# An attention kernel on eight cores: probabilities as the stationary operand of the value product

## The chip, the cores and the metric

One Trainium2 chip (trn2), all eight cores. Each core computes 256 of the 2048 rows of the output and receives the whole input, with its own rows first; the cores don't talk to each other. The metric is the device time in microseconds of the slowest core. Engines: TensorE (PE, weight loads PEld), VectorE (DVE), ScalarE (ACT), GpSimd (POOL) and SyncE (SP), which only issues DMAs here.

## The reference, cut to what matters

```python
x = L0_attn_z                                              # 1 x 2048 x 128
x = x + 0.5 * ffn(layernorm(x), w_gate, w_up, w_down)       # silu(gate) * up
x = x + attn(layernorm(x), ...)
x = x + 0.5 * ffn(layernorm(x), w_gate, w_up, w_down)

# attn: 16 heads of 64 columns, over all 2048 tokens
q = z @ wq @ fcq_w + fcq_b;  k = z @ wk @ fck_w + fck_b;  v = z @ wv @ fcv_w + fcv_b
scores = einsum('bihd,bjhd->bhij', q, k) / sqrt(64)
attn = softmax(scores, axis=-1)
out = einsum('bhij,bjhd->bihd', attn, v).reshape(b, n, 1024) @ fco_w + fco_b
```

## The kernel before, in words

All of it is one program with an instruction list for each engine; semaphores tie the lists together. It has three parts: a prologue (first feed-forward part, norms, folded weights, keys and queries), the attention loop, and an end (third norm and second feed-forward part on the core's 256 rows).

**Folding.** The keys of all heads are one matrix of 64 columns, since the heads' weights are folded into the queries (MH), and the values too: the heads' value and output weights are folded into GG. So the keys KK and the values TT are shared by all heads. Both are split in f16: a rounded part and the remainder. TT[:, tile, part, :] holds for each of the 16 tiles of 128 tokens 64 rounded values and 64 remainders.

**Blocks and steps.** Two heads times 256 rows make a block of QB = 512 query columns; there are BLOCKS = 8. A step takes KPS = 2 tiles of 128 keys, so SPB = 8 steps make a block and STEPS = 64 the loop. In step t:

- TensorE makes the scores of two tiles, transposed (128 keys x 512 queries each), by two matmuls per tile (L1333 and L1334; the second, of 66 rows, adds the queries' remainders and the shift that stands in for the row maximum), into one of two pairs of PSUM banks, S[t % 2].
- ScalarE (probabilities, L754) takes the exponential of the 1024 columns twice: rounded to f16 into the ring Ph (L763, 6 places) and in f32 into Pf (L773, 2 places).
- GpSimd (remainder, L561) subtracts the two into the f16 ring Pl (L569).
- TensorE multiplies with the values held stationary. products_hi (L1380) is one matmul of 512 columns per tile, stationary TT (rounded values and remainders, 128 columns), moving Ph, into the bank UB. products_lo_and_sums makes four column-tiled matmuls per tile side by side, each 32 stationary columns: two with the rounded values and moving Pl (L1404) into UB, and two with a matrix of ones, moving Ph and Pl (L1407), into SUMB. So UB holds values x queries, and SUMB the sums of the probabilities.

At a block's end ScalarE copies UB to U (copy_products, L776) and VectorE SUMB to sums (copy_sums, L1044); SP moves the sums to moved_sums by four DMAs (move_sums, L494). The job "out" multiplies U by GG (L1362), four f32 matmuls, and VectorE scales them by the inverted sums and adds them to X (add_products, L994).

**Maxima.** The softmax's shift must be known before a block's scores. So TensorE makes the scores of later blocks a second time, in rounded parts alone and as queries x keys: 16 units of 128 x 512 a block (score_tile, L1136), and VectorE reduces each to its maximum (L887). These "max" jobs and the "out" jobs take turns in two banks (job_banks); a job waits until the one two before it is freed. 26 units (AHEAD) are made before the loop. Where two units follow each other directly, TensorE makes them as two row-tiled halves of 64 rows that run side by side (half_tile, L1141); K_below is a copy of the keys for that, made by DMA. When a block's maxima are complete, VectorE sums them up in three stages (shift_stage, L851), GpSimd splits the shift in two f16 parts (split_shifts, L632) at a fixed place between two remainders, and four DMAs of SP (move_shifts, L485) put them into QL, where L1333 of the block's first step waits for them.

**The order of the work.** It is written out by hand. DOUBLE_CYCLES gives TensorE's loop: four steps of scores (t to t + 3), interleaved with the high products of t - 2 to t + 1, then the remainders and sums of the same four steps; UNIT_SLOTS says between which of them the maxima stand, and the output product stands at the end. VectorE follows the same slots. GpSimd's list is the remainders in order, with split_shifts and left_of_queries (the last query remainder, at LATE_STEP = 11) between them. In the last steps (SHARED, from step 52) VectorE takes half of every remainder (lo_share, L1032), and in every second of them also the rounding (ROUNDED_LATE, L1038), so that ScalarE makes only one exponential there. The last step's remainder is VectorE's alone. Then come the outputs of the last block, matmuls that only keep TensorE busy (keep_warm, L1414), and the end (AFTER).

## Time and profile before

| | us |
|---|---|
| median of 3 runs | 234.93 (234.3 to 235.86) |
| profiled execution: span of the slowest core (core 1); no other time of it is given | 231.7 |
| spans of the eight cores in it | 230.7 to 231.7 |
| granted clock of TensorE, mean of each core | 0.999 to 1.000 |
| TensorE busy | 215.7 (93%) |
| ScalarE busy | 180.8 (78%) |
| GpSimd busy | 169.2 (73%) |
| VectorE busy | 157.3 (68%) |

The profile is of one execution. Busy time is the union of an engine's instructions. A matmul's duration in it contains the way through the array, so durations of successive matmuls overlap; the pace of TensorE is read from the distance between starts. The third column of a group is what the engine idled before it and what ended that.

### The profile page before, as it was taken

To read this page: it belongs to the slowest core of one execution; us is meant where nothing else is said; L and a number is where in the kernel's file an instruction comes from. 1 tells how busy PE (TensorE), PEld (TensorE's weight loads), DVE (VectorE), ACT (ScalarE), POOL (GpSimd) and SP (SyncE) were. 2 spreads that over 40 slices of the span, in tenths; PEclk is the share of its full clock that TensorE was granted. 3 is DMA by queue.
4 is the path that set the end of the run, shared out by engine and by line. 5 is a ranking of instruction groups with operands and counts; after the bars stand their busy time and mean duration, and the time that the engine had idled before them with its cause. 6 is when DMAs were issued, how large, how long until landed. Compare 5 with 4: busy or idle time off the path is not lost.

```text
span 231.7 us, 4400 instructions; the slowest of 8 cores (230.7 to 231.7 us)
## 1 busy us (share of the span) xinstructions
PE 215.7 (93%) x1544; PEld 112.2 (48%) x1544; DVE 157.3 (68%) x364; ACT 180.8 (78%) x247; POOL 169.2 (73%) x157
## 2 busy tenths in 40 slices
PE   7789899999899989999999999999999999999774
PEld 7757467657533333443453453353345334434463
DVE  2389985999876837676864955856685456767552
ACT  3189869888889788789969969978996997888301
POOL 6436485271969987999889898898988987875210
DMA  5880000122100000000000000000000000000000
GB/s 138 218 178 4 0 3 3 34 57 59 24 14 0 0 3 1 0 0 4 1 0 3 1 0 3 0 5 2 0 2 3 0 1 0 3 2 3 0 0 23
DMA packets 15239, 4.59 MB, mean 20 GB/s; under 512 B 9241, under 2 KB 15026, under 8 KB 15218
## 3 DMA queue, kind: packets, MB, share of 16 engines
q1 hardware_dynamic: 14274, 3.73, 8.4%
q10 hardware_dynamic: 944, 0.59, 0.9%
q8 instruction: 12, 0.20, 0.4%
q14 instruction: 9, 0.07, 0.1%
HBM read 3.09 MB, written 0.13 MB: 14 GB/s over the span
## 4 chain that ended last, share of the span: by engine, by line
PE 50%; POOL 14%; DVE 11%; ACT 8%; issue 8%; DMA 5%; SPq 2%; POOLq 0%; DVEq 0%; ACTq 0%
POOL Pl L569 13%; PE banks L1404 8%; PE banks L1333 5%; DVE pm L887 5%; PE banks L1334 5%; PE banks L1380 4%; PE banks L1139 4%; PE banks L1132 4%; ACT work L773 4%; PE banks L1212 4%; DMA X<-in_z 3%; PE banks L1111 3%; PE banks L1362 2%; ACT Ph L763 2%; PE banks L1147 2%
## 5 line engine op out<-in xcount | busy, mean ns | idle before, releaser
L569 POOL TENSOR_TENSOR Pl<-work,Ph 128x1024 f16<-128x1024 f32 (+1 forms) x63 | 126.0, 2024 | 18.0 <-ACT work L773 13.6
L887 DVE TENSOR_REDUCE pm<-banks 128x1 f32<-128x512 f32 x128 | 83.1, 686 | 32.5 <-PE banks L1147 20.9
L763 ACT ACTIVATE Ph<-banks,scales 128x1024 f16<-128x1024 f32 x59 | 66.6, 1130 | 15.7 <-PE banks L1334 15.7
L773 ACT ACTIVATE work<-banks,scales 128x1024 f32<-128x1024 f32 x63 | 71.3, 1132 | 4.6 <-POOL Pl L569 2.9
L1333 PE MATMUL banks<-QQ,KK 128*128 128x512 f16 x128 | 48.7, 381 | 4.3 <-DMA QL<-shift_parts 1.6
L1334 PE MATMUL banks<-QL,K 66*128 66x512 f16 x128 | 48.6, 380 | 0.0
L1380 PE MATMUL banks<-Ph,TT 128*128 128x512 f16 x128 | 37.2, 378 | 0.3 <-DVE Ph L1038 0.3
L1139 PE MATMUL banks<-KK,QQ 128*128 128x512 f16 x90 | 32.9, 380 | 1.2 <-DVE pm L887 0.5
L1404 PE MATMUL banks<-Pl,TT 128*32 128x512 f16 x256 | 31.0, 381 | 0.6 <-POOL Pl L569 0.6
L1407 PE MATMUL banks<-Ph,ones 128*32 128x512 f16 x128 | 30.9, 381 | 0.0
L1407 PE MATMUL banks<-Pl,ones 128*32 128x512 f16 x128 | 30.9, 381 | 0.0
L1333 PEld LDWEIGHTS banks<-QQ,KK 128*128 128x128 f16 x128 | 12.6, 98 | 24.4 <-ACT work L773 7.1
L1380 PEld LDWEIGHTS banks<-Ph,TT 128*128 128x128 f16 x128 | 12.4, 97 | 15.0 <-ACT work L770 0.7
L1404 PEld LDWEIGHTS banks<-Pl,TT 128*32 128x32 f16 x256 | 11.2, 96 | 15.9 <-issue 4.4
L1334 PEld LDWEIGHTS banks<-QL,K 66*128 66x128 f16 x128 | 12.5, 98 | 11.3
L1139 PEld LDWEIGHTS banks<-KK,QQ 128*128 128x128 f16 x90 | 8.9, 100 | 16.6 <-DVE pm L887 8.3
L999 DVE SCALAR_TENSOR_TENSOR X<-banks,rsum,X 128x128 f32<-128x128 f32 x32 | 9.8, 346 | 10.5 <-PE banks L1362 10.2
L1414 PE MATMUL banks<-ident 128*128 128x128 f32 x90 | 13.6, 308 | 1.5 <-POOL ident L518 1.5
L1414 PEld LDWEIGHTS banks<-ident 128*128 128x128 f32 x90 | 12.6, 221 | 2.0 <-POOL ident L518 1.5
L817 DVE BATCH_NORM_STATS2 stats<-X 128x6 f32<-128x128 f32 x34 | 7.4, 279 | 7.2 <-DMA X<-in_z 7.2
L1041 DVE TENSOR_TENSOR Pl<-work,Ph 128x512 f16<-128x512 f32 x11 | 8.7, 794 | 5.0 <-ACT work L773 4.8
L1407 PEld LDWEIGHTS banks<-Ph,ones 128*32 128x32 f16 x128 | 10.8, 96 | 0.0
(169 smaller groups left out, 305.9 us busy)
## 6 DMA issues: line engine op xcount, KB each, us to landing
X<-in_z SPq DMA_DIRECT2D x4, 256.0 KB, 7.7
fo_u<-in_fco_w SPq DMA_DIRECT2D x1, 512.0 KB
QQ<-QQ SPq DMA_DIRECT2D x16, 32.0 KB, 1.9
QL<-shift_parts SPq DMA_DIRECT2D x28, 0.5 KB, 2.1
moved_sums<-fo_u SPq DMA_DIRECT2D x28, 1.0 KB, 2.0
fq<-in_fcq_w SPq DMA_DIRECT2D x1, 256.0 KB, 3.9
fk<-in_fck_w SPq DMA_DIRECT2D x1, 256.0 KB, 4.6
fv<-in_fcv_w SPq DMA_DIRECT2D x1, 256.0 KB, 5.2
```

Of the source, the lines that this page charges most:

```text
L569: nc.gpsimd.tensor_tensor(Pl[:, t % RING, part], Pf[:, t % 2, part], Ph[:, t % RING, part], ALU.subtract).then_inc(lo_ready, 1)
L763: nc.scalar.activation(Ph[:, t % RING, :].rearrange("p (k q) -> p k q", k=KPS), scores, ACT.Exp, scale=scales[:, 2:3])
L773: nc.scalar.activation(Pf[:, t % 2, :].rearrange("p (k q) -> p k q", k=KPS), scores, ACT.Exp, scale=scales[:, 2:3]).then_inc(exp_done, 1)
L887: return nc.vector.reduce_max(pm[:, block_ % 2, tile, chunk:chunk + 1], full, AXX)
L999: last = nc.vector.scalar_tensor_tensor(X[:, u, :], full[:, P * q:P * (q + 1)], rsum[:, q:q + 1], X[:, u, :], ALU.mult, ALU.add)
L1139: return nc.tensor.matmul(full, every(QQ, QB * block_ + first_of(tile)), KK[:, tokens(chunk)], start=True, stop=True)
L1333: nc.tensor.matmul(S[t % 2][:, k, :], KK[:, keys], QQ[:, tokens(g)], start=True, stop=False)
L1334: last = nc.tensor.matmul(S[t % 2][:, k, :], K1[0:SCORE_ROWS, keys], QL[0:SCORE_ROWS, tokens(g)], start=False, stop=True)
L1380: nc.tensor.matmul(UB, TT[:, KPS * js + k, :, :].rearrange("p a d -> p (a d)"), Ph[:, s % RING, QB * k:QB * (k + 1)], start=js == 0 and k ...
L1404: nc.tensor.matmul(UB[rows, :], TT[:, KPS * js + k, 0, rows], lo, start=False, stop=final, skip_group_check=True)
L1407: last = nc.tensor.matmul(SUMB[32 * n:32 * (n + 1), :], ones16[:, :], part, start=first, stop=final)
L1414: nc.tensor.matmul(bank[:, 0:P], ident[:, :], ident[:, :], start=True, stop=True)
```

## The change

- The value product is turned round: for each step, each of its two key tiles and each quarter q of the 512 queries, the 128 x 128 block of probabilities is the stationary operand, and the values stream. Three matmuls: Ph with 64 rounded values and a column of ones (65 columns), Ph with the 64 remainders (64 columns), Pl with the 65 columns again. All go to one bank, products[:, q, 0:65], with queries on the partitions; column 64 collects the sum of the probabilities. TT becomes 128 values and remainders, the ones, and one column of padding per tile.
- Products trail the scores by LAG = 4 steps, and remainders no longer come in bunches of four steps. TensorE's loop goes step by step: half of the scores, a maximum, the other half, (a second maximum where three are due), half of the products, the last maximum, the other half. All maxima are whole; half_tile and K_below go.
- At a block's end VectorE (normalise_products) inverts the four sums per partition and multiplies the products into U (128 x 256). A new job "turn" transposes U twice on TensorE, VectorE copies the result to UT, and a step later "out" makes two f32 matmuls with GG of half the former width (two heads' rows stand one below the other), which VectorE adds to X in one instruction. copy_products, copy_sums, move_sums, row_sums and add_products go.
- The shift is split by VectorE in two further stages of shift_stage, from a PSUM place in the former SUMB; split_shifts on GpSimd goes. The move to QL by DMA stays.
- G is made in two steps of four matmuls (128 rows, fvT with zeros outside the head's half) in place of four; GpSimd sets fvT to zero at the start.

```diff
-CYCLES = STEPS // 2
-CPB = SPB // 2
 RING = 6
+LAG = 4
+SUM_COLUMN = 2 * DK
+VALUE_STRIDE = 2 * DK + 2
-UNITS_PER_CYCLE = 4
+UNITS_PER_STEP = 2
-SHIFT_STAGES = 3
+SHIFT_STAGES = 5
+def units_before(step):
+    steps = step - EARLY
+    return min(AHEAD + UNITS_PER_STEP * steps + min(steps, CATCH_UP), BLOCKS * UNITS)
+def block_before(step):
+    g, j = divmod(step - LAG - 1, SPB)
+    return g if j == SPB - 1 and g >= 0 else None
...
+    fill(nc.gpsimd.memset(fvT[:, :, :, :], 0.0), 9)
...
@@ shift_stage @@
+                elif stage == 3:
+                    if g >= 2:
+                        dve.wait_ge(shift_written, SHIFT_MOVES * (g - 1))
+                    done = nc.vector.tensor_scalar(shift_parts[:, 0, :], shift, 1.0 / SHIFT_UNIT, None, ALU.mult)
+                elif stage == 4:
+                    done = nc.vector.scalar_tensor_tensor(shift_parts[:, 1, :], shift, 1.0 / SHIFT_UNIT,
+                                                          shift_parts[:, 0, :], ALU.mult, ALU.subtract)
...
+            def normalise_products(g):
+                dve.wait_ge(product_done, SPB * (g + 1))
+                if g >= 1:
+                    dve.wait_ge(job_free, JOB_INDEX["turn", g - 1] + 1)
+                nc.vector.reciprocal(rsum[:, :], products[:, :, DK]).then_inc(sums_inverted, 1)
+                dve.wait_ge(sums_inverted, g + 1)
+                nc.vector.tensor_tensor(U.rearrange("p s a d -> p a s d"), products[:, :, 0:DK].rearrange(
+                    "p (a s) d -> p a s d", a=2), rsum[:, :].rearrange("p (a s) -> p a s", a=2).unsqueeze(3).to_broadcast(
+                        [P, 2, 2, DK]), ALU.mult).then_inc(u_normalised, 1)
...
@@ VectorE's loop @@
+            for t in range(EARLY, STEPS):
+                if turned_at(t) is not None:
+                    normalise_products(turned_at(t))
+                if t - 2 in SHARED:
+                    lo_share(t - 2)
+                for unit in units_of(t):
+                    unit_job(unit)
+                if turned_at(t) is not None:
+                    job("turn", turned_at(t))
+                if out_at(t) is not None:
+                    job("out", out_at(t))
...
@@ TensorE @@
+            def products_may_begin(s):
+                g, js = divmod(s, SPB)
...
+                if js == 0 and g >= 1:
+                    pe.wait_ge(u_normalised, g)
+                pe.wait_ge(exp_done, s + 1)
...
+                if s < STEPS - 1:
+                    pe.wait_ge(lo_ready, s + 1)
...
+            def products_of(s, k):
+                js = s % SPB
...
+                tile = KPS * js + k
+                for q in range(TPB):
+                    at = QB * k + P * q
+                    high, low = Ph[:, s % RING, at:at + P], Pl[:, s % RING, at:at + P]
+                    high_values, low_values = TT[:, tile, DK:SUM_COLUMN + 1], TT[:, tile, 0:DK]
+                    nc.tensor.matmul(products[:, q, 0:DK + 1], high, high_values, start=first and q == 0, stop=False,
+                                     skip_group_check=True)
+                    nc.tensor.matmul(products[:, q, 0:DK], high, low_values, start=False, stop=False,
+                                     skip_group_check=True)
+                    last = nc.tensor.matmul(products[:, q, 0:DK + 1], low, high_values, start=False, stop=final,
+                                            skip_group_check=True)
...
+            for t in range(EARLY, STEPS):
+                s, units = t - LAG, units_of(t)
+                scores_may_begin(t)
+                score_half(t, 0)
+                for unit in units[:1]:
+                    job("max", unit)
+                score_half(t, 1)
+                for unit in units[1:-1]:
+                    job("max", unit)
+                if s >= 0:
+                    products_may_begin(s)
+                    products_of(s, 0)
+                for unit in units[1:][-1:]:
+                    job("max", unit)
+                if s >= 0:
+                    products_of(s, 1)
+                if turned_at(t) is not None:
+                    job("turn", turned_at(t))
+                if out_at(t) is not None:
+                    job("out", out_at(t))
```

## Rows read from the trace of the kernel before

**Rows 1.** The page: busy time, share of the span and instructions of each engine

```profile
PE 215.7 (93%) x1544; PEld 112.2 (48%) x1544; DVE 157.3 (68%) x364; ACT 180.8 (78%) x247; POOL 169.2 (73%) x157
```

**Rows 2.** The chain that ended last: start us, us, what; two starts of a block

```profile
122.81 0.39 PE banks L1333
...
142.08 0.39 PE banks L1333
```

**Rows 3.** One block: us, then PE, PEld, DVE, ACT, POOL busy, PEclk, DMA, GB/s

```profile
105.00:124.27 19.27, 18.91 (x139) 8.02 (x138) 12.79 (x26) 16.79 (x18) 17.35 (x12) 1.00 0.04 2
```

**Rows 4.** Timeline of TensorE in that loop: start us, us, engine, line, operation

```profile
124.22 0.39 PE L1147 MATMUL banks<-K_below,QQ 64*128 64x512 f16 x1
124.54 0.39 PE L1404 MATMUL banks<-Pl,TT 128*32 128x512 f16 x2
...
124.77 0.38 PE L1404 MATMUL banks<-Pl,TT 128*32 128x512 f16 x2
```

**Rows 5.** Timeline of ScalarE and GpSimd in the loop

```profile
119.63 1.11 ACT L773 ACTIVATE work<-banks,scales 128x1024 f32<-128x1024 f32 x1
...
120.63 1.12 ACT L763 ACTIVATE Ph<-banks,scales 128x1024 f16<-128x1024 f32 x1
120.82 8.40 POOL L569 TENSOR_TENSOR Pl<-work,Ph 128x1024 f16<-128x1024 f32 x4 [1.06 <-ACT work L773]
```

**Rows 6.** Timeline of TensorE ahead of the loop: f16 and f32 matmuls of few columns

```profile
29.11 1.51 PE L1212 MATMUL banks<-w_down,work 128*128 128x128 f16 x24 [0.98 <-DVE XTL L883]
30.46 0.38 PE L1132 MATMUL banks<-XT,w_t 128*128 128x512 f16 x1
...
49.05 1.00 PE L1257 MATMUL banks<-wv_scaled,X1T 128*128 128x64 f32 x8
49.89 0.38 PE L1139 MATMUL banks<-KK,QQ 128*128 128x512 f16 x1
```

**Rows 7.** Groups of weight loads by form: busy us, mean ns of one, idle before

```profile
L1380 PEld LDWEIGHTS banks<-Ph,TT 128*128 128x128 f16 x128 | 12.4, 97 | 15.0 <-ACT work L770 0.7
L1404 PEld LDWEIGHTS banks<-Pl,TT 128*32 128x32 f16 x256 | 11.2, 96 | 15.9 <-issue 4.4 <-POOL Pl L569 1.7
...
L1257 PEld LDWEIGHTS banks<-wv_scaled,X1T 128*128 128x128 f32 x32 | 4.0, 192 | 1.3 <-issue 1.2
...
L1111 PEld LDWEIGHTS banks<-ident,first_shift 128*2 128x2 f32 x4 | 0.3, 82 | 0.2
```

**Rows 8.** Groups of VectorE's operations: busy us, mean ns of one, idle before

```profile
L887 DVE TENSOR_REDUCE pm<-banks 128x1 f32<-128x512 f32 x128 | 83.1, 686 | 32.5 <-PE banks L1147 20.9 <-PE banks L1139 10.7
...
L883 DVE TENSOR_TENSOR TT<-banks,TT 128x256 f16<-128x256 f32 x4 | 1.7, 420 | 0.1
```

**Rows 9.** Timeline of TensorE at a block's output product

```profile
135.78 1.21 PE L1362 MATMUL banks<-GG,fo_u 128*128 128x128 f32 x8
136.82 0.38 PE L1333 MATMUL banks<-QQ,KK 128*128 128x512 f16 x1
```

**Rows 10.** Timelines of GpSimd and TensorE at the start of the loop

```profile
67.00 10.47 POOL L569 TENSOR_TENSOR Pl<-work,Ph 128x1024 f16<-128x1024 f32 x5 [1.43 <-ACT work L773]
77.43 0.24 POOL L638 TENSOR_SCALAR shift_scaled<-shift 128x4 f32<-128x4 f32 x1
...
82.11 0.39 PE L1333 MATMUL banks<-QQ,KK 128*128 128x512 f16 x1 [1.41 <-DMA QL<-shift_parts]
```

**Rows 11.** Timelines of TensorE, GpSimd and VectorE at the end of the loop

```profile
184.53 0.39 PE L1333 MATMUL banks<-QQ,KK 128*128 128x512 f16 x1
...
201.00 3.19 POOL L569 TENSOR_TENSOR Pl<-work,Ph 128x512 f16<-128x512 f32 x2 [0.68 <-PE banks L1407]
...
210.04 0.39 PE L1333 MATMUL banks<-QQ,KK 128*128 128x512 f16 x1
...
217.42 0.38 PE L1404 MATMUL banks<-Pl,TT 128*32 128x512 f16 x2
...
221.91 0.49 DVE L817 BATCH_NORM_STATS2 stats<-X 128x6 f32<-128x128 f32 x2
```

More of the change, by code:

```diff
@@ L61 @@
 SCORE_ROWS = DK + 2
-SUM_ROWS = DK
-SHIFT_MOVES = SUM_MOVES = 4 * 16
+SHIFT_MOVES = 4 * 16
 GEN_BANKS = 4
@@ L166, with units_of @@
 CASTS = [step for step in SCALAR_BEFORE if step[0] == "cast"]
[L169 to L172 removed]
+def units_before(step):
+    steps = step - EARLY
+    return min(AHEAD + UNITS_PER_STEP * steps + min(steps, CATCH_UP), BLOCKS * UNITS)
+def units_of(step):
+    return [divmod(n, UNITS) for n in range(units_before(step), units_before(step + 1))]
 def shift_stages_at(unit):
@@ L181, in shift_stages_at @@
     return [(block, stage) for stage in stages] if block >= 2 else []
-SINGLE = CYCLES - 1
-DOUBLE_CYCLES = range(1, SINGLE, 2)
-LAST_DOUBLE = DOUBLE_CYCLES[-1]
-def units_of_double(cycle):
-    return units_of(cycle) + units_of(cycle + 1)
-def products_due(cycle):
-    g, c = divmod(cycle, CPB)
-    return [("out", g - 1)] if c == 1 and g >= 1 else []
-def out_at_end(cycle):
-    return bool(products_due(cycle)) and cycle != LAST_DOUBLE
-UNIT_SLOTS = ("first scores", "second scores", "first product", "second product", "third scores", "third product",
-              "fourth scores", "fourth product", "remainders")
@@ L209, in units_behind @@
-def units_behind(cycle, what):
-    units = units_of_double(cycle)
-    room = {"second scores": len(units) > 8, "third product": len(units) > 9, "fourth scores": 0,
-            "fourth product": 2, "remainders": 2}
-    if out_at_end(cycle):
-        room = {"fourth scores": len(units) > 8, "fourth product": 2, "remainders": 0}
-    at = 0
-    for slot in UNIT_SLOTS:
-        n = int(room.get(slot, 1))
-        if slot == what:
-            return units[at:at + n]
-        at += n
-def maxima_behind(cycle, *slots):
-    return [("max", unit) for what in slots for unit in units_behind(cycle, what)]
@@ L229, in jobs_of, with turned_at, out_at @@
-def jobs_of(cycle):
-    return maxima_behind(cycle, *UNIT_SLOTS) + products_due(cycle)
-JOBS = [job for cycle in DOUBLE_CYCLES for job in jobs_of(cycle)] + [("out", BLOCKS - 1), ("sums", BLOCKS - 1)]
+def block_before(step):
+    g, j = divmod(step - LAG - 1, SPB)
+    return g if j == SPB - 1 and g >= 0 else None
+def turned_at(step):
+    return block_before(step)
+def out_at(step):
+    return block_before(step - 1)
+def jobs_of(step):
+    jobs = [("max", unit) for unit in units_of(step)]
+    if turned_at(step) is not None:
+        jobs.append(("turn", turned_at(step)))
+    if out_at(step) is not None:
+        jobs.append(("out", out_at(step)))
+    return jobs
@@ L235 @@
+JOBS = [job for step in range(EARLY, STEPS) for job in jobs_of(step)] + [("turn", BLOCKS - 1), ("out", BLOCKS - 1)]
 JOB_INDEX = {job: n for n, job in enumerate(JOBS)}
-def block_ends(cycle):
-    return cycle % CPB == 0 and CPB <= cycle <= CYCLES
-SHARED = [t for t in range(STEPS) if t >= 2 * TAIL_CYCLE]
-ROUNDED_LATE = [t for t in SHARED if t % 2 == 0 and t >= 2 * (TAIL_CYCLE + 1)]
+SHARED = [t for t in range(STEPS) if t >= TAIL_STEP]
+ROUNDED_LATE = [t for t in SHARED if t % 2 == 0 and t >= TAIL_STEP + 2]
@@ L1166, in around @@
                     return
-                if what in NO_BANK or (what == "G" and i % 2):
+                if what in NO_BANK:
                     return
@@ L1294, in around, with scores_may_begin @@
                     pe.wait_ge(fc_in["fo"], 16 * 2)
[L1295 to L1305 removed]
+                    for k in range(TPB):
+                        pair = TPB * i + k
+                        last = nc.tensor.matmul(full[:, P * k:P * (k + 1)],
+                                                fvT[:, pair, :, :].rearrange("p a d -> p (a d)"), fo[:, pair, :],
+                                                start=True, stop=True)
                 last.then_inc(gen_full[bank_and_use(what, i)[0]], 1)
[L1308 removed]
+            def scores_may_begin(t):
                 g, j = divmod(t, SPB)
@@ L1480, in _ @@
+            for s in range(STEPS - LAG, STEPS):
+                if s == STEPS - 1:
+                    keep_warm(gate_banks[0], WARM_WAIT)
+                products_may_begin(s)
+                for k in range(KPS):
+                    products_of(s, k)
+            job("turn", BLOCKS - 1)
+            job("out", BLOCKS - 1)
             keep_warm(SUMB, WARM_END)
```

321 lines of the change are left out of this document (68 added, 253 removed), and 2 rows, old and new, of the table SCALAR_BEFORE.

## The prediction

> **What bounds the kernel now.** I read the page's busy shares first, then one stretch of the attention loop, then the loop's groups, the timeline of TensorE inside a block, and the ends of the loop. TensorE is busy 93% of the span [rows 1]. The loop repeats exactly: a score matmul (L1333) that waited for the same exponential stands in the chain at 122.81 and again at 142.08 us, and so on for four blocks, so a block of eight steps takes 19.27 us, 2.41 us a step [rows 2]. In one such block TensorE is busy 18.91 us, ScalarE 16.79, GpSimd 17.35, VectorE 12.79, at a granted clock of 1.00 [rows 3].
>
> What is in these 18.91 us? In steady stretches a 512-column matmul starts 0.217 us after the one before (124.77 after 124.54) whatever its profiled 0.38 us [rows 4]. Four column-tiled matmuls (two L1404, two L1407) share one such pass. A step has 4 score passes, 2 passes of high products, 2 passes of four remainders and sums; so a block has 64 passes = 13.9 us. Its 16 maxima take 13 passes (10 whole, 3 pairs of halves) = 2.8 us, and the 8 pieces of the output product 1.1 us. That is 17.8. The rest is changes of tiling: behind a pair of halves the next start comes 0.32 us later, not 0.22, so 0.1 us each time [rows 4], some nine times a block. So TensorE sets the pace, with half a microsecond to spare at most. The others' floors are close: an exponential of 1024 columns starts 1.00 us after the one before, 2.0 us a step (119.63, 120.63) and GpSimd's remainder takes 2.10 us when it isn't starved (four in 8.40) [rows 5].
>
> **The probabilities become stationary.** Out go, per step, 4 passes (0.87 us). In come 2 tiles x 4 quarters x 3 = 24 matmuls of 65, 64 and 65 columns, each with its own load of 128 columns: 1536 in all. All hangs on c, the time from one such start to the next; 1 ns of it is 1.5 us of kernel. The nearest row is the 24 f16 matmuls of 128 columns at L1212: first start 29.11, next instruction's start 30.46, so 56 ns each, load included, which is 128 columns at the full 2.4 GHz (granted clock 1.00), 53.3, plus 2.7 [rows 6]. By the same 2.7, 65 columns give 29.8 ns if the load stays hidden. Is the load short enough? Loads are profiled at 82 ns for a few f32 columns, 192 for 128 f32 columns, 96 for 32 f16 columns and 97-98 for 128 f16 columns [rows 7]. Taking 82 ns as the fixed part, f32 costs 0.86 ns a column, 32 f16 columns about 14 ns and 128 f16 columns only about 16 ns: under the 27 ns in which 65 columns stream. What speaks against: in f32 64 columns aren't cheaper than 128. Eight passes of 64 columns take 0.84 us (49.05 to 49.89, L1257) [rows 6], 105 ns each, and eight of 128 columns 1.04 us, 130 each [rows 9], so half the stream saves little: 105 is about the 110 ns that an f32 load lasts beyond its fixed part, and there the load sets the pace. For f16 no row has fewer than 128 columns behind a full load. Bounds for c: 27 ns (streaming alone) and 56 ns (no shorter than the nearest row). I take 31 ns, near the low end, as the 16 ns of load lies under the stream.
>
> The Trainium skill ("TensorE: Matmul & The Clock Gate", Back-to-back issue gap) speaks against such small matmuls: it gives about 81 ns for a load and matmul of 128 columns in sustained streams. This case's 56 ns [rows 6] is well below it, so the sum goes by the row; by the page's figure a step's products would take 1.94 us in place of 0.74.
>
> **TensorE's new block.** Scores 32 x 0.217 = 6.9; maxima, now all whole, 16 x 0.217 = 3.5 (0.65 more than the 13 passes); products 192 x 0.031 = 6.0; turn and output: two f32 transposes and four f32 pieces, where eight pieces now take 1.04 us (135.78 to 136.82) [rows 9], so about 0.8 with their starts. No tiling changes are left (the 66-row score matmul shows none): 17.2 us. One wait is new: the first product of a block waits for VectorE's normalise_products (a reciprocal of four columns and one multiply of 256 PSUM columns, for which the nearest row has 0.42 us, about 0.7 together with a hop) [rows 8]. It queues behind one maximum (0.69 us in rows 8) and has 1.08 us of scores and maximum on TensorE as cover. I take 0.3 us a block, bounds 0 and 1.0. Behind it on VectorE wait the next maxima, whose banks TensorE needs only half a step later. So 17.5 us a block, 2.18 a step, against GpSimd's 16.8 and ScalarE's 16.0: TensorE still leads, GpSimd is 96% used and next.
>
> **What leaves ScalarE and GpSimd.** copy_products and split_shifts go; each took under a microsecond a block on an engine that doesn't bound, and the 96% above is without them. VectorE loses copy_sums, four scaled adds and the sums, and gains two split stages, the turn copy and one add of 256 columns: less than before in all, and before it stood at 12.79 of 19.27 us [rows 3]. SP loses the sums' DMAs and those of K_below; nobody waits at that time.
>
> **The shift wait.** split_shifts of block 1 stands behind five remainders on GpSimd (at 77.43 us), and TensorE idles 1.41 us until its DMA lands (scores of step 8 at 82.11) [rows 10]. In VectorE's hands the split is done some 6 us earlier, right behind unit (1, 15). What is late next is ScalarE: step 4's scores may begin when the exponentials of step 2 end: GpSimd's first remainder starts at 67.00, behind step 0's exponentials, and two more steps of 2.0 us, less 0.2 of hop, make 70.8; then four steps of 2.18 and two extra maxima: step 8 at 80.0, so 2.1 us gained. The prologue ends in the same VectorE chain; two fewer copies of G and one more memset on GpSimd, ahead of the wait for the first statistics, I price at 0, bounds -0.5 and +0.5.
>
> **The tail.** From step 51 on VectorE takes half the remainders. Now 13 steps (scores of step 50 at 184.53, of 63 at 210.04) take 25.5 us, 1.96 each [rows 11]. New: 0.87 + 24 x 0.031 = 1.61 on TensorE, a GpSimd half 1.60 (two in 3.19) [rows 11]; I take 1.72, bounds 1.65 and 1.96. The last 7.8 us from the last scores to the last product (217.8) hang on exponentials and remainders, and stay. From there to the third norm's statistics (221.91) 4.1 us pass [rows 11]: new are reciprocal, multiply, transposes, copy, products, add, with hops 3.1 us. The 9.8 us behind stay.
>
> **Sum.** Step 8 at 80.0; 42 steps x 2.18 = 91.6, step 50 at 171.6; 2.2 + 12 x 1.72 + 7.8 = 30.6, last product at 202.2; + 3.1 + 9.8 = 215.1 against the span of 231.7. The median of the runs, 234.93, lies 3.2 us above this span, so 218.3: I say 218.
>
> **Rivals.** (1) The load, or the issue of two instructions, sets the pace, and c = 56 ns. For: the f32 rows above, and that nothing in the trace issues faster than one TensorE instruction per 27 ns for long (four matmuls and their loads in 0.217 us) [rows 4]. Against: the 16 ns. A step is then 0.87 + 0.43 + 1.34 + 0.14 = 2.78, 42 of them 116.8, a tail step 2.27: last product near 238, total 254, slower. It decides from c = 43 ns, where a block is 19.8 us and the tail loses what the start gains. (2) The load is 16 ns but isn't hidden behind so short a stream: c = 46, a step 2.54, total about 239; against it speaks that L1212 hides it wholly. (3) c is as forecast, but GpSimd leads: at 2.10 us it has 0.08 us of room a step, and a hop per step or the late queries (1.4 us at step 11) make a step 2.30: 42 x 0.12 = 5 us more, 223. Or the new wait at the block's start costs its 1.0: + 5 us as well. (4) Loads of Ph and Pl aren't pulled ahead of so short a matmul at all: then c is a load's whole 98 ns [rows 7], a step 3.79, a tail step 3.22, the total about 315. L1212's 56 ns with the same loads is against it [rows 6].
> The Trainium skill's 81 ns (page and section above) would give about 288.
>
> **Chances.** Forecast (c 28 to 35 ns, 213 to 222) 0.55; rival 3 or c up to 41 (222 to 231) 0.21; rival 2, 0.10; rival 1, 0.12; rival 4, 0.02. A measurement of this kernel tells about 1%, 2.3 us, from no change. Faster by over 1%: 0.76, the first two; within 1%: 0.04, the lower part of rival 2; slower: 0.20. The range goes from 212 (c = 27, where GpSimd's 2.10 holds and gives 214.5, less the bounds of prologue and wait) to 238, which leaves out rivals 1 and 4 and a part of 2.
>
> **What would show it.** In the changed profile: starts within the run of 24 at 0.37 us for twelve (right), 0.55 (rival 2) or 0.67 (rival 1); the block's period 17.5 us; GpSimd busy over 90% in a block; no idle time of L1333 that ends with DMA QL; the first product of a block idle by at most 0.3 us after VectorE; tail steps near 1.7 us. Wrong would be: loads of Ph and Pl longer than 98 ns, a granted clock under 1.00 in the loop, or a period set by waits for GpSimd.

## The result and the profile after

The changed kernel takes 219.65 us (median of four runs, 219.23 to 220.54) against 234.62 us of the kernel before on the same chip: ratio 0.937, interval 0.933 to 0.942. The forecast was 218 in a range of 212 to 238. Medians and ratios leave out executions in which cores of one die ran at a lower clock; of all the runs in this document that was one, of 238.92 us. The profiled execution took 220.54 us; its slowest core, core 6, spans 218.5 us. That core and core 4 have a mean granted clock of 0.992, the others 1.000; core 3, one of these, spans 217.9 us, and in the loop it is 0.65 us ahead of core 6 throughout.

The page of the changed kernel, its part on busy time, answers to [rows 1]; the second row is the granted clock in 40 slices of the span, in tenths of full speed. The windows of core 6 over one block answer to [rows 3]; their columns are the stretch, its length, and each engine's busy time with its instructions.

```profile
PE 202.7 (93%) x2404; PEld 137.5 (63%) x2404; DVE 158.9 (73%) x355; ACT 176.6 (81%) x237; POOL 164.8 (75%) x137
...
PEclk9999969999999999999999999999999999999999
```

```profile
97.50:115.00 17.50, 17.34 (x252) 11.30 (x251) 12.81 (x25) 16.87 (x17) 17.50 (x10) 1.00 0.03 2
```

TensorE is as busy as before, at 93% of a shorter span. The clock falls once, in the sixth slice (27.3 to 32.8 us), well before the loop. GpSimd is now busy the whole block, but that isn't its pace. Its timeline:

```profile
93.85 39.77 POOL L530 TENSOR_TENSOR Pl<-work,Ph 128x1024 f16<-128x1024 f32 x19
134.08 6.32 POOL L530 TENSOR_TENSOR Pl<-work,Ph 128x1024 f16<-128x1024 f32 x3 [0.46 <-ACT work L721]
```

Nineteen remainders follow one another at 39.77 / 19 = 2.09 us, eight of them 16.7 us, which is 96% of a block of 17.38. GpSimd works off what the late query remainders just before 93.85 had put it behind, and at 134.08 it waits for ScalarE for the first time since. TensorE waits for no remainder between steps 8 and 50: TensorE sets the pace.

Groups of the product matmuls and their loads, from the page, answer to [rows 7]:

```profile
L1289 PE MATMUL banks<-TT,Ph 128*128 128x65 f16 x512 | 57.8, 192 | 2.5 <-POOL Pl L530 1.6
...
L1289 PEld LDWEIGHTS banks<-TT,Ph 128*128 128x128 f16 x512 | 47.9, 98 | 12.2 <-DVE fo_u L971 3.7
...
L1293 PEld LDWEIGHTS banks<-TT,Pl 128*128 128x128 f16 x512 | 47.1, 96 | 0.0
```

The timeline of TensorE has twelve of these matmuls between two others, and the entry of a block:

```profile
116.91 0.19 PE L1289 MATMUL banks<-TT,Ph 128*128 128x65 f16 x1
116.94 0.19 PE L1291 MATMUL banks<-TT,Ph 128*128 128x64 f16 x1
116.97 0.20 PE L1293 MATMUL banks<-TT,Pl 128*128 128x65 f16 x1
...
117.27 0.38 PE L1225 MATMUL banks<-QQ,KK 128*128 128x512 f16 x1
...
126.26 0.38 PE L1226 MATMUL banks<-QL,K 66*128 66x512 f16 x1
126.81 0.20 PE L1289 MATMUL banks<-TT,Ph 128*128 128x65 f16 x1 [0.17 <-DVE fo_u L971]
```

Twelve starts take 117.27 - 116.91 = 0.36 us, so c = 30 ns. The profiled 190 ns of one overlap with those of its neighbours, and so do the loads of 96 to 98 ns: in the window above 251 of them fit into 11.30 us. At a block's start the first product comes 0.55 us after the last score matmul where 0.22 would do: the new wait costs 0.33 us.

The block's period stands in the chain of waits, where VectorE's normalise_products recurs, and which answers to [rows 2]:

```profile
108.95 0.43 DVE fo_u L971
...
126.33 0.44 DVE fo_u L971
```

A block takes 17.38 us where it took 19.27. The first scores of steps 0, 8, 50 and 63 on core 6, and the third norm's statistics, stand in its timelines; they answer to [rows 10, 11]:

```profile
64.72 0.38 PE L1225 MATMUL banks<-QQ,KK 128*128 128x512 f16 x1 [1.01 <-DVE QL L922]
...
82.51 0.38 PE L1225 MATMUL banks<-QQ,KK 128*128 128x512 f16 x1
...
173.49 0.38 PE L1225 MATMUL banks<-QQ,KK 128*128 128x512 f16 x1
...
198.26 0.39 PE L1225 MATMUL banks<-QQ,KK 128*128 128x512 f16 x1 [0.24 <-ACT work L721]
...
208.72 0.49 DVE L750 BATCH_NORM_STATS2 stats<-X 128x6 f32<-128x128 f32 x2
```

Put together:

| | before | forecast | after |
|---|---|---|---|
| scores of step 0 to step 8 | 18.45 | 16.3 | 17.8 |
| step 8 to step 50 | 102.4 | 91.6 | 91.0 |
| step 50 to step 63 | 25.5 | 22.8 | 24.8 |
| step 63 to the end of the last product | 7.8 | 7.8 | 7.4 |
| to the statistics of the third norm | 4.1 | 3.1 | 3.05 |
| to the end | 9.8 | 9.8 | 9.8 |

Before, step 0 stood at 63.66 us (on core 1); here at 64.72. In the forecast's 16.3, this 63.66 is the origin. The table's "after" is the same within 0.03 us on every core, but for steps 0 to 8 on core 4: there the granted clock falls at the loop's start (mean 0.62 from 64 to 68 us), and they take 19.2.

### The profile page after: what moved, and what is told of

It is laid out like the page before. It is cut to its first block, busy times and chain, and to the rows that moved or that the text cites. A ratio compares the mean times of both kernels' runs of the same rounds, so it can differ in the third digit from the quotient of the medians.

```text
span 218.5 us, 6073 instructions; the slowest of 8 cores (216.3 to 218.5 us)
## 1 busy us (share of the span) xinstructions
PE 202.7 (93%) x2404; PEld 137.5 (63%) x2404; DVE 158.9 (73%) x355; ACT 176.6 (81%) x237; POOL 164.8 (75%) x137
## 4 chain that ended last, share of the span: by engine, by line
PE 63%; DVE 13%; ACT 8%; issue 8%; DMA 3%; POOL 3%; POOLq 0%; SPq 0%; DVEq 0%; ACTq 0%
PE banks L1044 10%; PE banks L1225 8%; PE banks L1226 8%; ACT work L721 6%; PE banks L1289 5%; PE banks L1293 5%; DVE pm L829 5%; PE banks L1291 5%; PE banks L1037 4%; PE banks L1108 4%; PE banks L1016 4%; DMA X<-in_z 3%; POOL Pl L530 3%; PE banks L1256 2%; PE banks L1141 2%
## 5 line engine op out<-in xcount | busy, mean ns | idle before, releaser
L829 DVE TENSOR_REDUCE pm<-banks 128x1 f32<-128x512 f32 x128 | 85.9, 688 | 26.7 <-PE banks L1044 26.4
L1289 PE MATMUL banks<-TT,Ph 128*128 128x65 f16 x512 | 57.8, 192 | 2.5 <-POOL Pl L530 1.6
L1293 PE MATMUL banks<-TT,Pl 128*128 128x65 f16 x512 | 57.8, 194 | 0.0
L1291 PE MATMUL banks<-TT,Ph 128*128 128x64 f16 x512 | 57.5, 191 | 0.0
L1289 PEld LDWEIGHTS banks<-TT,Ph 128*128 128x128 f16 x512 | 47.9, 98 | 12.2 <-DVE fo_u L971 3.7
L1291 PEld LDWEIGHTS banks<-TT,Ph 128*128 128x128 f16 x512 | 47.2, 96 | 12.0
L1044 PE MATMUL banks<-KK,QQ 128*128 128x512 f16 x128 | 47.4, 380 | 1.9 <-DVE pm L829 1.6
L1293 PEld LDWEIGHTS banks<-TT,Pl 128*128 128x128 f16 x512 | 47.1, 96 | 0.0
L1044 PEld LDWEIGHTS banks<-KK,QQ 128*128 128x128 f16 x128 | 12.7, 100 | 14.2 <-DVE pm L829 6.3
L960 DVE TENSOR_TENSOR Pl<-work,Ph 128x512 f16<-128x512 f32 x12 | 11.7, 973 | 1.1 <-ACT work L721 0.9
L503 POOL TENSOR_SCALAR minus_mean<-meanvar 128x4 f32<-128x4 f32 x6 | 1.4, 239 | 14.5 <-DVE meanvar L753 14.5
L613 ACT ACTIVATE sg<-banks 128x512 f32<-128x512 f32 (+1 forms) x15 | 8.3, 555 | 3.9 <-PE banks L1037 3.0
```

The costliest lines, as they stand in the source:

```text
L829: return nc.vector.reduce_max(pm[:, block_ % 2, tile, chunk:chunk + 1], full, AXX)
L960: nc.vector.tensor_tensor(Pl[:, t % RING, part], Pf[:, t % 2, part], Ph[:, t % RING, part], ALU.subtract).then_inc(lo_share_ready, 1)
L1044: return nc.tensor.matmul(full, every(QQ, QB * block_ + first_of(tile)), KK[:, tokens(chunk)], start=True, stop=True)
L1289: nc.tensor.matmul(products[:, q, 0:DK + 1], high, high_values, start=first and q == 0, stop=False, skip_group_check=True)
L1291: nc.tensor.matmul(products[:, q, 0:DK], high, low_values, start=False, stop=False, skip_group_check=True)
L1293: last = nc.tensor.matmul(products[:, q, 0:DK + 1], low, high_values, start=False, stop=final, skip_group_check=True)
```

## The experiments

Each kernel's ratio is against the kernel before on the same chip. The experiments fall into three groups, each on a chip of its own: first the values stationary again, the 96 columns, the 16 columns and the three buffers; then the changed kernel again, the split on GpSimd, the maxima ahead and no rounding; then the last three. The changed kernel came out at 0.937 above and at 0.942 in the second group, so differences of under 1% are read only inside one group, and in the first, where the changed kernel is missing, only from steps in the traces. Where a step is timed, it is on a core with a granted clock of 1.000 or close.

**The changed kernel again**, unedited, as the measure for the others of its group.

> The changed kernel itself again, as the measure for the runs beside it on this chip: 0.935 to 0.942 of the kernel before.

Measured: 220.89 us, 0.942 (0.938 to 0.947). On core 1 step 0 to 8 takes 17.80 us, 8 to 50 90.98, 50 to 63 24.79: what the table above shows is no feature of core 6.

**Values stationary again, in the new loop.** The block's layout and the loop by steps stay; only the product goes back to the operands of before, and the shift leaves the bank that the sums need again:

```diff
-        shift_later = SUMB[:, 0:TPB]
+        shift_later = OUT[:, 0, 0:TPB]
...
-                for q in range(TPB):
-                    at = QB * k + P * q
-                    high, low = Ph[:, s % RING, at:at + P], Pl[:, s % RING, at:at + P]
...
+                hi, lo = (part[:, s % RING, QB * k:QB * (k + 1)] for part in (Ph, Pl))
+                nc.tensor.matmul(UB, TT[:, tile, 0:P], hi, start=first, stop=False, skip_group_check=True)
+                for n in range(2):
+                    rows = slice(32 * n, 32 * (n + 1))
...
+                for n, part in ((2, hi), (3, lo)):
+                    last = nc.tensor.matmul(SUMB[32 * n:32 * (n + 1), :], TT[:, tile, DK:DK + 32], part, start=first,
+                                            stop=final)
```

> The changed kernel in all but the products: per tile one matmul of 512 columns with the values stationary, and the four column-tiled ones, as before; its output is not the reference's, since the turn and the normalisation then read UB and not queries by values. Theory (the gain is the shorter stream, 24 x 30 ns in place of 4 x 217 ns a step, and the change of tiling that the bunches of four steps kept rare): per block 64 passes 13.9 + maxima 3.5 + turn and output 0.8 + 16 tiles with two changes of tiling each at 0.1 us, 3.2 = 21.4 us against 17.4; total near 219.7 + 4 x 5.25 + 3 in the tail = 243, slower than before (234.6). Rival (the gain comes from the order by steps, the shifts and the shorter end, and the orientation is worth little): block under 18.5 us, total under 226.

Measured: 257.64 us, 1.101 (1.095 to 1.106), so a good 14 us more than expected. On core 1 the excess is 3.8 us in steps 0 to 8, which the expectation had left out, 3.3 in 8 to 50, 3.2 in 50 to 63 and 0.9 behind; on core 3, with a mean clock of 0.987, steps 0 to 8 take 2.8 us more still. TensorE's timeline on core 1 has one tile's products:

```profile
109.99 0.38 PE L1287 MATMUL banks<-Ph,TT 128*128 128x512 f16 x1
110.30 0.39 PE L1290 MATMUL banks<-Pl,TT 128*32 128x512 f16 x2
110.31 0.39 PE L1293 MATMUL banks<-Ph,TT 128*32 128x512 f16 x1
...
110.63 0.39 PE L1045 MATMUL banks<-KK,QQ 128*128 128x512 f16 x1
110.86 0.38 PE L1287 MATMUL banks<-Ph,TT 128*128 128x512 f16 x1
```

The step from the whole matmul to the four tiled ones takes 0.31 us and the step back 0.32, where a start otherwise follows in 0.22. That is 0.1 us for each change of tiling, the price that [rows 4] had for the halves, and here four times a step: ten passes at 0.217 and 0.4 make 2.6 us, and a step inside a block takes 2.61. The kernel before held this down by its order (four steps' tiled products together); the loop by steps alone makes things worse, so the loop by steps needs products without tiling. The opposite, the new products in the old bunches of four steps, was not run: how much of the gain the order adds to the turned product stays open.

**A load that isn't quick.** Three quarters of the stationary columns:

```diff
-                    high, low = Ph[:, s % RING, at:at + P], Pl[:, s % RING, at:at + P]
-                    nc.tensor.matmul(products[:, q, 0:DK + 1], high, high_values, start=first and q == 0, stop=False,
+                    high, low = Ph[:, s % RING, at:at + 96], Pl[:, s % RING, at:at + 96]
+                    nc.tensor.matmul(products[0:96, q, 0:DK + 1], high, high_values, start=first and q == 0, stop=False,
```

> The changed kernel with only 96 of each 128 queries as stationary columns in the three product matmuls (a quarter of the queries is left out); the streams stay 65, 64 and 65 columns. Theory (a load of 128 f16 columns costs about 16 ns beyond its fixed 82 because it is quicker per column than others, and so hides under 27 ns of stream): 96 columns lose that quickness, the load lasts about 82 + 40 = 122 ns, the pace goes to 40 to 43 ns a matmul, twelve in 0.50 us, step 2.30 us, total 231 to 235. Rival (a load's time hardly depends on its columns at all): load 94 to 98 ns, twelve in 0.36 us, total 219 to 220.

Measured: 237.66 us, 1.014 (1.008 to 1.020), above the 231 to 235 expected: a step takes 2.48 us, not 2.30. First one of TensorE's three groups of these loads on core 4, then its timeline:

```profile
L1293 PEld LDWEIGHTS banks<-TT,Pl 128*96 128x96 f16 x512 | 64.0, 125 | 0.0
```

```profile
110.14 0.19 PE L1289 MATMUL banks<-TT,Ph 128*96 128x65 f16 x1
...
110.62 0.21 PE L1293 MATMUL banks<-TT,Pl 128*96 128x65 f16 x1
110.66 0.38 PE L1044 MATMUL banks<-KK,QQ 128*128 128x512 f16 x1
```

The smaller load lasts longer, 125 ns in place of 96, and twelve matmuls take 0.52 us in place of 0.36: c = 43 ns. By the forecast's working, 125 - 82 = 43 ns is the part of the load that isn't fixed, and it sets the pace, being longer than the stream's 27. So the row that the forecast leaned on (a full f16 load is only 16 ns beyond the fixed 82) is what makes the change pay, and c = 43 is also where rival 1 put the turning point: a block of 19.84 us (101.98 to 121.83 on core 4), 19.8 in the forecast, and a kernel 1.4% slower than before. The Trainium skill ("TensorE: Matmul & The Clock Gate", Weight-path perf modes — Fast Weight Load (FWL) and DoubleRow) says that the fast weight load is on when the number of weights is 128 and the type isn't FP32; the two durations, 96 and 125 ns, agree with that rule.

**A shorter stream.** The middle matmul streams 16 of its 64 columns:

```diff
-                    high_values, low_values = TT[:, tile, DK:SUM_COLUMN + 1], TT[:, tile, 0:DK]
+                    high_values, low_values = TT[:, tile, DK:SUM_COLUMN + 1], TT[:, tile, 0:16]
...
-                    nc.tensor.matmul(products[:, q, 0:DK], high, low_values, start=False, stop=False,
+                    nc.tensor.matmul(products[:, q, 0:16], high, low_values, start=False, stop=False,
```

> The changed kernel with the middle product matmul (Ph with the values' remainders) over 16 columns in place of 64; 48 of the 64 remainder columns are left out. Theory (the stream sets the pace, and the load of 16 ns hides under it down to about 16 ns): the middle one takes 10 to 19 ns, twelve matmuls 0.28 to 0.31 us, TensorE's step 1.9 us; then GpSimd's 2.10 us a step takes over, block 16.9 to 17.1, total about 2 us lower. Rival (a floor near 30 ns for a load and a matmul, by issue or load, that 65 columns happen to meet): twelve in 0.36 us, nothing changes.

Measured: 220.69 us, 0.942 (0.935 to 0.948); the expectation had twelve in 0.28 to 0.31 us. Timelines of TensorE and of GpSimd, core 2:

```profile
112.01 0.20 PE L1289 MATMUL banks<-TT,Ph 128*128 128x65 f16 x1
112.04 0.17 PE L1291 MATMUL banks<-TT,Ph 128*128 128x16 f16 x1
...
112.35 0.38 PE L1044 MATMUL banks<-KK,QQ 128*128 128x512 f16 x1
```

```profile
92.09 73.18 POOL L530 TENSOR_TENSOR Pl<-work,Ph 128x1024 f16<-128x1024 f32 x35
```

Twelve take 0.34 us instead of 0.36, so with the 65-column ones at 30 ns the four short ones take about 25 ns each though their columns stream in 7: there is a floor, and the 65-column matmul lies just above it. No run tells whether the load or the issue sets it. The Trainium skill ("TensorE: Matmul & The Clock Gate", Back-to-back issue gap) has an issue floor of about 25 ns for up to 64 columns; this run agrees for 16 columns, while behind the 64 columns of the changed kernel the next start comes 0.03 us later (116.94 to 116.97 above). The floor says why the kernel gains so little: eight short matmuls a step at some 5 ns less are 0.04 us, 1.7 us in the 42 steps from 8 to 50, and there 1.6 are measured (89.4 us against 91.0). It isn't GpSimd: its 35 remainders follow each other without a gap, 2.09 us each, but a step still takes 2.13, and TensorE waits for none of them there.

**The shift split back on GpSimd**, three stages on VectorE and split_shifts between two remainders, four steps ahead of the block, three for block 1 (the whole edit moves more lines than these):

```diff
-SHIFT_STAGES = 5
+SHIFT_STAGES = 3
+SHIFTS_AHEAD = 4
...
+                g = t // SPB + 1
+                if g < BLOCKS and t == SPB * g - (SHIFTS_AHEAD if g > 1 else SHIFTS_AHEAD - 1):
+                    split_shifts(g)
```

> The changed kernel with the shift split by GpSimd between two remainders, as before. Theory (moving the split is worth the wait at block 1, and a little where GpSimd is nearly full): GpSimd reaches the split of block 1 some 3 us later than VectorE does, TensorE waits 1.3 to 2 us for DMA QL at step 8, and GpSimd's block, 16.9 + 0.7 = 17.6 us, passes TensorE's 17.4: total 2 to 3.5 us above a1_after. Rival (TensorE's block covers GpSimd's 0.7 us and step 8 comes late anyway, since VectorE's maxima bound the start): within 0.7 us of a1_after.

Measured: 223.00 us, 0.952 (0.947 to 0.956); the changed kernel beside it 220.89, 0.942. The idle times of TensorE, by waits, on core 5:

```profile
PE banks L1234 <- DMA QL<-shift_parts: 3.4, 3, 1.5
```

The wait that the change removed is back, 1.24 us of it at step 8 as in [rows 10] (there 1.41), the rest at two later blocks, the last of them in the tail. Step 0 to 8 takes 18.8 us (17.8 without), 8 to 50 91.5 (91.0), 50 to 63 26.0 (24.8), and the end behind it is 0.3 shorter. So the split on VectorE is worth 2.1 us. The block of the steady loop, 17.39 us, is the same either way; the 17.6 expected of a GpSimd that passes TensorE did not come.

**Both maxima ahead of the products at a block's start**, as more cover for normalise_products:

```diff
-                for unit in units[1:-1]:
+                ahead = units[1:] if turned_at(t) is not None else units[1:-1]
+                for unit in ahead:
...
-                for unit in units[1:][-1:]:
+                for unit in units[1 + len(ahead):]:
```

> The changed kernel with both maxima of a block's first product step ahead of the products that wait for normalise_products. Theory (those products wait 0.33 us a block for VectorE, and nothing else is due): the wait falls to about 0.1, block 17.2 us, total 1.0 to 1.6 us below a1_after. Rival (GpSimd, busy 16.9 of 17.4 us, or VectorE's maxima take the place at once): block stays within 0.1 us of 17.38, total within 0.5 us.

Measured: 219.26 us, 0.936 (0.930 to 0.942), 1.6 us under the changed kernel of its group. A block takes 17.17 us (scores of step 24 at 114.57, of 32 at 131.74 on core 3), 0.21 less. From step 8 to 50 five blocks begin their products, and this stretch is 1.07 us shorter (89.9 against 91.0); at the last two there are no maxima left to put ahead, and step 50 to 63 stays at 24.79. So 1.1 of the 1.6 us is the cover's; for the rest the steps show nothing. Its windows:

```profile
114.57:131.74 17.17, 17.17 (x252) 11.19 (x249) 12.78 (x26) 16.57 (x17) 17.17 (x10) 1.00 0.03 2
```

TensorE has no idle time left in the block. Neither has GpSimd, which here too works off its backlog at 2.09 us a remainder, under the 2.15 us of a step. The wait was real and could be covered. The same kernel again, in the third group, gave 219.36 us, 0.935 (0.933 to 0.938).

> The kernel of e7_cover again, beside the two that build on it: 0.930 to 0.942 of the kernel before.

**The early extra maxima five steps later.** The forecast's start was 1.4 us too short. The chain of waits of the changed kernel tells what is late there; each piece has its start, its length and what it is:

```profile
66.00 7.96 DVE pm L829 x13
...
74.95 0.61 DVE pm L829
```

For 8 us the chain is VectorE's: thirteen maxima without a gap, at 0.61 us each; between 73.97 and 74.95 stand the five stages of the shift. The first steps have no products yet, so TensorE's list runs through their score matmuls and maxima quickly, and two banks hold it to VectorE's pace. This kernel has the block-start edit above, and in addition takes the catch-up units five steps later:

```diff
+LATER = 5
...
-    return min(AHEAD + UNITS_PER_STEP * steps + min(steps, CATCH_UP), BLOCKS * UNITS)
+    return min(AHEAD + UNITS_PER_STEP * steps + min(max(steps - LATER, 0), CATCH_UP), BLOCKS * UNITS)
```

> e7_cover with the four extra maxima in steps 7 to 10 in place of 2 to 5. Theory (the loop's start is bound by VectorE, whose 13 maxima run back to back for 8 us while TensorE waits for it in steps 2 to 5): step 8 comes 16.4 to 16.9 us after step 0 in place of 17.8; TensorE does the four maxima later (+0.9 us), so step 50 comes 0.3 to 0.8 us earlier, total 0.3 to 0.8 us lower. Rival (ScalarE's 2.0 us a step and GpSimd, which is full to step 40, hold the start just as long): no change within 0.3 us.

Measured: 217.86 us, 0.929 (0.926 to 0.932); the same without the late units 0.935, so 1.5 us lower where 0.3 to 0.8 were expected. The chain of the start, core 1:

```profile
63.86 3.09 DVE pm L830 x5
...
67.87 1.12 ACT Ph L712
68.98 1.01 ACT work L722
...
70.04 0.39 PE banks L1226
```

VectorE leads for five maxima only; then the scores of step 4 wait for step 2's exponentials. That is the bound which the forecast had named: it comes second. Step 0 to 8 takes 15.8 us (62.58 to 78.39) with fewer maxima in it; at step 13, when the late units have been made up for, 26.98 us have passed, against 28.31 with the block-start edit alone. The 1.3 us in these thirteen steps are nearly all of the 1.5 us gained.

**Three f32 buffers.** The tail's forecast was 2.0 us too short. The chain of waits there, in the changed kernel, core 6:

```profile
197.60 1.61 POOL Pl L530
...
199.28 1.12 ACT work L721
200.42 0.34 DVE Ph L957
200.76 0.69 issue
201.45 1.61 POOL Pl L530
```

GpSimd's half of one step frees a place in Pf; into it goes ScalarE's f32 exponential; VectorE rounds it; then comes the next GpSimd half. It is a ring through three engines, closed by Pf's two places. GpSimd's timeline has its period:

```profile
193.40 3.17 POOL L530 TENSOR_TENSOR Pl<-work,Ph 128x512 f16<-128x512 f32 x2 [1.02 <-issue]
197.59 3.17 POOL L530 TENSOR_TENSOR Pl<-work,Ph 128x512 f16<-128x512 f32 x2 [1.02 <-issue]
```

4.19 us for two steps. To open the ring, Pf gets a third place (every Pf[:, t % 2] likewise, and the wait for VectorE's share):

```diff
+PF_RING = 3
...
-                if t >= 2:
-                    act.wait_ge(lo_ready, t - 1)
+                if t >= PF_RING:
+                    act.wait_ge(lo_ready, t - PF_RING + 1)
```

> The changed kernel with three buffers for the f32 probabilities (Pf) in place of two; ScalarE's f32 exponential of a step waits for the remainder three steps back. Theory (the tail's 1.91 us a step is a loop through the two buffers: f32 exponential 1.12, rounding on VectorE 0.9, GpSimd's half 1.6, back to ScalarE, some 4.1 us for two steps): the tail falls to 1.65 to 1.75 us a step, total 2 to 3 us lower, near 217.5; the block stays 17.4. Rival (the tail is bound by GpSimd's halves themselves, slowed by VectorE on the same data, or by TensorE): tail stays at 1.9 us a step, total within 0.5 us of 219.7.

Measured: 220.76 us, 0.942 (0.938 to 0.947); near 217.5 was expected. But the tail did get shorter: step 50 to 63 takes 23.25 us on core 2 in place of 24.8. From step 63 to the last product it then takes 8.3 us in place of 7.4 (both on cores at clock 1.0). GpSimd's and VectorE's timelines, core 2:

```profile
191.18 3.17 POOL L531 TENSOR_TENSOR Pl<-work,Ph 128x512 f16<-128x512 f32 x2 [0.68 <-PE banks L1294]
195.04 3.18 POOL L531 TENSOR_TENSOR Pl<-work,Ph 128x512 f16<-128x512 f32 x2 [0.68 <-PE banks L1294]
...
197.12 1.65 DVE L958 CAST Ph<-work 128x1024 f16<-128x1024 f32 x1
```

The pairs come 3.86 us apart, and VectorE's rounding of step 62, which lasted 0.90 us before, lasts 1.65 beside GpSimd and holds the last remainders. Of the 1.5 us gained 0.9 are given back in the last step. The 0.7 us that remain on cores at a clock of 1.000 can't be told from the medians: the changed kernel isn't in this group, and on core 7, the slowest, with a mean clock of 0.984, the last stretch takes 9.8 us.

**No rounding on VectorE** (ScalarE makes both exponentials to the end):

```diff
-ROUNDED_LATE = [t for t in SHARED if t % 2 == 0 and t >= TAIL_STEP + 2]
+ROUNDED_LATE = []
```

> The changed kernel without VectorE's rounding in the last steps: ScalarE makes both exponentials of every step. Theory (the tail's 1.91 us a step is the loop f32 exponential, rounding, GpSimd's half, back to ScalarE, and VectorE's work on the same rows slows GpSimd's halves from 1.16 to 1.6 us): without rounding ScalarE's 2.0 us a step leads, GpSimd's halves shorten to 1.2 to 1.4 us, 13 steps take 26 us in place of 24.8, the end behind the last scores gets 0.5 to 1 us shorter; total within 1.5 us of a1_after, more likely above. Rival (rounding only loads VectorE): tail under 24 us, total 1 us or more below a1_after.

Measured: 220.30 us, 0.941 (0.935 to 0.946), which can't be told from the changed kernel of its group. ScalarE leads now, at 2.0 us a step, and step 50 to 63 takes 25.6 us, 0.8 more; from step 63 to the last product it takes 6.2, 1.2 less. GpSimd's halves and VectorE's, core 2:

```profile
188.68 1.67 POOL L530 TENSOR_TENSOR Pl<-work,Ph 128x512 f16<-128x512 f32 x1 [0.34 <-ACT work L721]
190.69 1.16 POOL L530 TENSOR_TENSOR Pl<-work,Ph 128x512 f16<-128x512 f32 x1 [0.34 <-ACT work L721]
```

```profile
188.63 0.69 DVE L960 TENSOR_TENSOR Pl<-work,Ph 128x512 f16<-128x512 f32 x1 [1.32 <-ACT work L721]
...
191.03 1.36 DVE L960 TENSOR_TENSOR Pl<-work,Ph 128x512 f16<-128x512 f32 x1
```

The same half takes GpSimd 1.67 or 1.16 us, and VectorE 0.69 or 1.36: whichever of the two begins first keeps its short time, and the other lasts longer, by somewhat less than was left of the first. So the 1.60 of [rows 11] isn't GpSimd's own time either.

**All together**: both edits of the kernel with the late units, three places in Pf, and ScalarE rounding step 62:

```diff
-ROUNDED_LATE = [t for t in SHARED if t % 2 == 0 and t >= TAIL_STEP + 2]
+ROUNDED_LATE = [t for t in SHARED if t % 2 == 0 and TAIL_STEP + 2 <= t < STEPS - 2]
```

> e9_later with three buffers for the f32 probabilities, and no rounding by VectorE in step 62. Theory (with three buffers the tail took 23.25 us in place of 24.8, but the end behind the last scores 8.2 in place of 7.2, since VectorE stood behind the last rounding): tail 23.3 to 24.3, end 6.5 to 7.2 us, total 1 to 2 us below e9_later. Rival (VectorE and GpSimd slow each other, and what the tail gains the end loses): within 0.5 us.

Measured: 216.91 us, 0.923 (0.920 to 0.925), against 0.929 without the last two edits. Step 50 to 63 takes 23.25 us (core 2) where it took 24.8 without (core 1), and from there to the last product 7.4 as before: this time the third buffer's 1.5 us stay in the trace, though the end did not fall to the 6.5 to 7.2 expected. The medians show 0.95 of it; in this profile the cores at a clock of 0.999 to 1.000 span 212.5 to 212.9 us, those at 0.991 up to 215.1, and the slowest core counts. It is the fastest version found: 0.923, where the changed kernel has 0.937 and 0.942 on two chips.

## Why the prediction came out as it did

**Right.** c, on which all hung: 31 ns forecast, 30 measured. The reading behind it, that a full f16 load has only 16 ns beyond its fixed part, was tried from the other side: with 125 ns loads c is 43. The block: 17.5 forecast, 17.38 measured. The new wait: 0.3 and 0.33 us, and that one maximum more ahead of the products hides it was shown by the kernel with more cover. GpSimd at 96% of a block; that it would lead next is not shown, as TensorE still led in the fastest loops run (2.13 us a step against 2.09). The shift's wait for its DMA is gone, and brought back it costs 2.1 us in all, of it 1.0 in steps 0 to 8 and the rest mostly at later blocks, which I had not priced. The end's chain, 3.1 and 3.05.

**Wrong: step 8 at 80.0.** It came at 82.5. 1.1 us is that the prologue ended later on this core (64.72 against 63.66). TensorE's timelines of core 6 and of core 3 tell why; the first line of each answers to the 29.11 of [rows 6]:

```profile
28.55 2.65 PE L1108 MATMUL banks<-w_down,work 128*128 128x128 f16 x24 [0.98 <-DVE XTL L825]
30.99 0.63 PE L1037 MATMUL banks<-XT,w_t 128*128 128x512 f16 x1
```

```profile
29.54 1.51 PE L1108 MATMUL banks<-w_down,work 128*128 128x128 f16 x24 [0.98 <-DVE XTL L825]
30.89 0.38 PE L1037 MATMUL banks<-XT,w_t 128*128 128x512 f16 x1
```

From there to step 0 core 3 takes 34.5 us (to 64.07), just as the kernel before did (29.11 to 63.66): from there on the prologue's edits cost nothing, as priced. Core 6 takes 36.2. It loses 1.6 us where its clock falls, and had come 0.6 us earlier to this point than core 1 before. 1.4 us is the step "what is late next is ScalarE". Late next was VectorE with thirteen maxima at 0.61 us. [rows 8] gave me a maximum's 0.69 us, and I never added them up for the first steps, where the new loop has four more of them than its share. Moving the extra ones out of these steps put ScalarE in the lead and gained 1.5 us. The 2.1 us that I had the start gain were 0.65. Behind the same maxima the split ended 10.2 us after step 0 (at 74.95 us), not 14.5 as before (at 78.1): 4 us earlier, where I had said some 6.

**Wrong in size: the tail's 1.72 us a step.** It measured 1.91 (24.8 us for 13 steps), inside the bounds of 1.65 to 1.96. I had summed TensorE's work and GpSimd's half and taken the longer. What sets the period is the ring ScalarE, VectorE, GpSimd through two buffers, and operations in it that are slower because two engines run at once. The third buffer took it to 1.79. What holds it there no run tells.

**A small error the other way.** The 3.2 us that I put between a span and the median are 1.15 here (219.65 against 218.5). An execution's time is some 2.0 us above its slowest core's span (1.96 to 2.19 wherever both are on record); the rest is where the profiled execution happened to lie, 0.9 above the median here (220.54), and by the same 2.0 us some 1.2 below it before. The sum of spans was short by 3.4 us: 2.5 at the start and 2.0 in the tail, against 0.6 and 0.5 gained in the steady steps and at the end. Two misses of one sign and this one of the other leave the total within 1.7 us; that closeness is in part luck.

**The rivals.** 0.36 us for twelve refutes rivals 1, 2 and 4 for this kernel. Rival 1's mechanism, a load that sets the pace, exists: it is the 96-column kernel. Of rival 3 the wait was the small one, and a GpSimd that leads the steady loop showed itself in no run.

## What to carry to other kernels

Which operand is stationary is a question of the load: where a full f16 block of 128 columns is loaded behind a stream of 65, the pair costs 30 ns here, and the form gets rid of tiled matmuls, of which each change to and fro costs 0.1 us and which therefore dictate the order of a loop. An engine that is busy 100% of a stretch may be working off a backlog: take its pace from its own operations, and look who waits for it. Look for the ring through several engines and a pair of buffers wherever work is shared out at a loop's end; the longest engine's time isn't its period. At a loop's start ask which engine's list runs ahead of the missing work, and count its instructions.

## What the runs showed of the hardware

- A load of 96 f16 columns takes 125 ns and paces a 65-column matmul to 43 ns; one of 128 columns takes 96 ns and hides. One of 32 columns takes 96 ns too [rows 7].
- Matmuls over the whole array, each with a full load, follow each other no faster than about 25 ns apart even with 16 columns to stream. Column-tiled ones start together (110.30 and 110.31 us).
- A change between tiled and whole matmuls costs 0.1 us, both ways: 0.31 and 0.32 us from start to start where it is 0.22 otherwise.
- In the prologue of core 6 the granted clock falls to 0.50 (1.2 GHz), behind a wait of TensorE of 0.98 us; core 3 has the same wait and keeps its clock. The 24 matmuls there start 102 ns apart in place of 56, and the fall costs this core 1.6 us.
- VectorE and GpSimd slow each other where both subtract or round between SBUF buffers: GpSimd's half 1.16 us alone and 1.67 beside VectorE, VectorE's cast of 1024 columns 0.68 to 1.65 us. VectorE's maxima, which read PSUM and one operand only, leave GpSimd's whole remainder at 2.09 us. That the two share a path into SBUF is an inference from these durations; no run isolates it. The Trainium skill ("SBUF — State Buffer", SBUF: two separate sides) describes a port pair that is held for a whole instruction either by one of GpSimd or by one of VectorE that has two SBUF inputs or works in a mode with two ports. The subtractions agree: the one that began first kept its time (0.69 us at 188.63, 1.16 at 190.69) and the other was longer. Which mode VectorE's cast works in no trace shows.
